# A graph network's three GCN layers: flags and edge weights of a chunk in PSUM, the bias by a TensorE product, one VectorE operation per table row chunk, and the last ReLU moved beside the scatter

## What was changed

Flags `AS` (one buffer in place of two) and edge weights `ew_p` of a chunk are put into PSUM by ScalarE, one chunk ahead, where flags alone were put into SBUF two chunks ahead. `sdT` holds, per chunk and slot, the square root of the degree; a TensorE product of it with `bmat` (the bias in 14 diagonal blocks) is accumulated with the product of the sums, so that `relu(dis * (z + b/dis)) * dis` becomes `max(z', 0) * dis2` in one VectorE operation, with `dis2 = dis * dis`. To make room in PSUM, the transposed sums and their product are handled in two parts (4 and 3 tiles), the dense blocks have one transpose buffer (`pT`) in place of two in the first two layers, and the third layer has one buffer for its last product (`pR[1]`) in place of two. In the third layer a chunk's rows are stored without bias, ReLU and x1; the last stage loads x1 as `EA` and does these with two more VectorE operations per chunk, and its statistics and bias stand in PSUM. The diff, cut:

```diff
-        AS = sb("AS", [P, 2, D, C1])
...
+        bmat = sb("bmat", [C, 2, W])
+        dis2 = deg
+        sdT = sb("sdT", [C, 2, P])
...
-        pT, pR = (ps[:, 4, :], ps[:, 5, :]), (ps[:, 6, :], ps[:, 7, :])
-        pM = pT[1]
-        TR1 = flat[:, 0:W]
-        HS1 = flat[:, 1024:1024 + W].rearrange("p (t f) -> p t f", f=D)
+        TR1 = ps[:, 0, :]
+        HS = flat[:, 512:512 + W]
+        HS3 = HS.rearrange("p (t f) -> p t f", f=D)
+        SL = pT = ps[:, 3, :]
+        pR = ps[:, 4, :], ps[:, 5, :]
+        pM = pR[0]
+        AS = flat[:, 3072:3072 + D * C1].rearrange("p (f t) -> p f t", t=C1)
+        ew_p = flat[:, 3072 + D * C1:3072 + D * C1 + C]
+        est_p = ps[:, 6, 0:4 * C].rearrange("p (i t) -> p i t", t=C)
+        b2_p = ps[:, 6, 64:64 + D]
...
                 def load(k, b, free=None):
                     if free is not None:
                         need(S["l_pre"], CH * l + free)
-                        if l == 2:
-                            need(S["l_y"], CH * l + free)
+                        if l < 2:
+                            need(S["l_tr"], (k + (CH * l - 1)) * 2)
                     sp.dma_start(XD[:, b], tab_slots(l, k)).then_inc(l_in[b], 16)
-                    if l == 2:
-                        sp.dma_start(EA[:, b], slots(x1_dram, k)).then_inc(l_in[b], 16)
+                    if l < 2:
+                        sp.dma_start(sdT[:, b, :], sdT_dram[bass.ds(k * C, C), :]).then_inc(l_in[b], 16)
...
+                sp.dma_start(EA[:, b], slots(x1_dram, k)).then_inc(l_in[b], 16)
...
+            last.then_inc(S["srcT_ps"], 1)
+            for i in range(4):
+                n = min(P, T - i * P)
+                last = tr(ps[0:n, 6, i * P:(i + 1) * P], first[:, i * P:i * P + n], ident[:, :])
             last.then_inc(S["srcT_ps"], 1)
...
-                def gcn(k, b):
+                def sums_T(b, q0, q1):
+                    for q in range(q0, q1):
+                        last = tr(TR1[:, (q - q0) * P:(q - q0 + 1) * P], PR[:, b, 2 * q:2 * q + 2, :].rearrange("p t f -> p (t f)"),
+                                  ident[:, :])
+                    last.then_inc(S["l_tr"], 1)
+
+                def bias_rows(b, c0, c1):
+                    mm(HS[:, c0:c1], lhsT=sdT[:, b, :], rhs=bmat[:, l, c0:c1], start=True, stop=False,
+                       skip_group_check=True)
+
+                def products(b, q0, q1):
+                    for q in range(q0, q1):
+                        last = mm(HS[:, q * P:(q + 1) * P], lhsT=TS[0][:, b, q, :], rhs=Wb[:, :], start=(l == 2), stop=True,
+                                  skip_group_check=True)
+                    return last
+
+                def gcn(k, b, half):
                     at = CH * l + k
                     pe.wait_ge(S["l_pre"], at + 1)
-                    if not (isinstance(k, int) and at < 1):
-                        pe.wait_ge(S["l_ev"], at)
-                    pairs_T(TR1, PR[:, b], S["l_tr"])
-                    pe.wait_ge(S["l_ev"], at + 1)
-                    if not (isinstance(k, int) and at < 1):
-                        pe.wait_ge(S["l_zfree"], at)
-                    for q in range(7):
-                        last = mm(HS1[:, 2 * q:2 * q + 2, :].rearrange("p t f -> p (t f)"), lhsT=TS[0][:, b, q, :],
-                                  rhs=Wb[:, :], start=True, stop=True)
-                    last.then_inc(S["l_z"], 1)
+                    since(S["l_ev"], at * 2)
+                    sums_T(b, 0, 4)
+                    since(S["l_y"], at)
+                    if l < 2:
+                        pe.wait_ge(l_in[b], l * 2 * HALF + (half + 1) * 32)
+                        bias_rows(b, 0, 512)
+                        bias_rows(b, 512, W)
+                    pe.wait_ge(S["l_ev"], at * 2 + 1)
+                    sums_T(b, 4, 7)
+                    products(b, 0, 4)
+                    pe.wait_ge(S["l_ev"], at * 2 + 2)
+                    products(b, 4, 7).then_inc(S["l_z"], 1)
...
+                        since(S["b_ev"], at)
+                        pairs_T(pT, DI[:, s % RING], S["b_tr"], np_, r // 2)
...
-                        since(S["c_u"], m - 3)
+                        since(S["c_u"], m - 2)
                         for q in range(r2 // 2):
-                            last = mm(pR[b2][0:np2, q * P:(q + 1) * P], lhsT=H_T[:, b2, q * P:q * P + np2], rhs=center2[:, :],
+                            last = mm(pR[1][0:np2, q * P:(q + 1) * P], lhsT=H_T[:, b2, q * P:q * P + np2], rhs=center2[:, :],
                                       start=True, stop=True)
...
-                def flags(k, b):
+                def flags(k):
                     at = CH * l + k
-                    if not (isinstance(k, int) and at < 2):
-                        act.wait_ge(S["l_scan"], at - 1)
+                    since(S["l_scan"], at)
                     nc.scalar.sem_inc(S["turn"], 1)
-                    fn(AS[:, b, :, 1:C1], same[:, bass.ds(k * C, C)].unsqueeze(1).to_broadcast([P, D, C]),
-                       ACT.Copy).then_inc(S["l_as"], 1)
-
-                def gcn(k, b, more=True):
+                    fn(AS[:, :, 1:C1], same[:, bass.ds(k * C, C)].unsqueeze(1).to_broadcast([P, D, C]), ACT.Copy)
+                    fn(ew_p, ew[:, bass.ds(k * C, C)], ACT.Copy).then_inc(S["flags_in"], 1)
+
+                def gcn(k, b):
                     at = CH * l + k
-                    act.wait_ge(S["l_tr"], at + 1)
-                    if not (isinstance(k, int) and at < 2):
-                        act.wait_ge(S["l_z"], at - 1)
-                    fn(TS[0][:, b].rearrange("p q m -> p (q m)"), TR1, ACT.Copy).then_inc(S["l_ev"], 1)
-                    if more:
-                        flags(k + 2, b)
-
-                flags(0, 0)
-                flags(1, 1)
+                    if not isinstance(k, int) or k + 1 < CH:
+                        flags(k + 1)
+                    since(S["l_z"], at - 1)
+                    for h, (q0, q1) in enumerate(((0, 4), (4, 7))):
+                        act.wait_ge(S["l_tr"], at * 2 + h + 1)
+                        fn(TS[0][:, b, q0:q1, :].rearrange("p q m -> p (q m)"), TR1[:, 0:(q1 - q0) * P], ACT.Copy).then_inc(S["l_ev"], 1)
+
+                flags(0)
...
+            for l in range(2):
+                last = tt(bmat[:, l, :].rearrange("p (t f) -> p t f", f=D), over_rows(b_bc[l][0:C, :], C, C), repeat(ident[0:C, 0:C], D),
+                          ALU.mult)
...
-            do(v.memset(AS[:, :, :, 0:1], 0.0))
+            do(tt(dis2[:, :], dis[:, :], dis[:, :], ALU.mult))
...
-                    tt(B[:, 0:D, 1:C1].rearrange("p f t -> p t f"), GX[:, b], repeat(ew[:, cs], D), ALU.mult).then_inc(S["l_gfree"], 1)
+                    dve.wait_ge(S["flags_in"], at + 2)
+                    tt(B[:, 0:D, 1:C1].rearrange("p f t -> p t f"), GX[:, b], repeat(ew_p, D), ALU.mult).then_inc(S["l_gfree"], 1)
                     dve.wait_ge(S["l_gfree"], at + 1)
-                    dve.wait_ge(S["l_as"], at + 1)
-                    v.tensor_tensor_scan(SS[:, b2, 0:D].rearrange("p f t -> p (f t)"), AS[:, b2].rearrange("p f t -> p (f t)"),
+                    v.tensor_tensor_scan(SS[:, b2, 0:D].rearrange("p f t -> p (f t)"), AS.rearrange("p f t -> p (f t)"),
                                          B[:, 0:D].rearrange("p f t -> p (f t)"), 0.0, ALU.mult, ALU.add).then_inc(S["l_scan"], 1)
                     dve.wait_ge(S["l_scan"], at + 1)
-                    dve.wait_ge(l_in[b2], l * HALF + (half + 1) * (32 if l == 2 else 16))
+                    dve.wait_ge(l_in[b2], (l * 2 * HALF) + (half + 1) * (32 if l < 2 else 16))
                     dve.wait_ge(l_out[0][b2], l * HALF + half * 16)
-                    if not (isinstance(k, int) and at < 2):
-                        dve.wait_ge(S["l_tr"], at - 1)
+                    since(S["l_tr"], (at - 1) * 2)
                     tt(PR[:, b2], SS[:, b2, 0:D, 1:C1].rearrange("p f t -> p t f"), XD[:, b2], ALU.add).then_inc(S["l_pre"], 1)
 
                 def rows_of(k, b, j):
                     b2, half, cs, at = b % 2, j * 2 + b // 2, bass.ds(k * C, C), CH * l + k
-                    if not (isinstance(k, int) and k == 0):
-                        dve.wait_ge(S["l_y"], at)
                     dve.wait_ge(S["l_z"], at + 1)
-                    tt(U[:, :, :], HS1, repeat(dis[:, cs], D), ALU.mult).then_inc(S["l_zfree"], 1)
-                    dve.wait_ge(S["l_zfree"], at + 1)
-                    do(tt(U[:, :, :], U[:, :, :], over_rows(b_bc[l][:, :], C), ALU.add))
                     dve.wait_ge(l_out[1][b2], l * HALF + half * 16)
                     if l < 2:
-                        stt(out=Y0[:, b2], in0=U[:, :, :], scalar=0.0, in1=repeat(dis[:, cs], D), op0=ALU.max,
-                            op1=ALU.mult).then_inc(S["l_y"], 1)
+                        stt(out=Y0[:, b2], in0=HS3, scalar=0.0, in1=repeat(dis2[:, cs], D), op0=ALU.max, op1=ALU.mult).then_inc(S["l_y"], 1)
                     else:
```

(131 more changed lines are left out.)

## What the kernel has to compute

```python
N, E, D, H = 100000, 50000, 64, 4          # nodes, edges (sorted by dst), width, heads

def attention(x, edge_attr, src, dst, ...):          # first block
    hn = (x @ W_node).reshape(N, H, 16)
    he = (edge_attr @ W_edge).reshape(E, H, 16)
    logits = leaky_relu(w_k[src] + w_q[dst] + w_e, 0.01)
    attn = softmax of logits over the edges of one dst
    out = segment_sum(hn[src] * attn, dst, N)
    return out + bias + x

def gcn_conv(h, W, b):                               # self loops of weight 1 are added to the edges
    deg = segment_sum(ew, col, N)
    dis = where(deg > 0, rsqrt(deg), 0)
    msg = (h @ W)[row] * (dis[row] * ew * dis[col])
    return segment_sum(msg, col, N) + b

x = layernorm(x + attention(x, ...))
h = gcn_conv(x, W0, b0)
h = gcn_conv(relu(h), W1, b1)
h = relu(gcn_conv(relu(h), W2, b2))
return layernorm(x + h)                              # all float32
```

## Baseline

| | us |
|---|---|
| median of 3 runs | 3525.28 (3520.43 to 3525.4) |
| profiled execution | 3523.12 (span 3521.3) |
| GpSimd busy over the span | 2624.1 (75%) |
| VectorE | 2066.9 (59%) |
| TensorE matmul / weight load | 1514.2 (43%) / 1357.8 (39%) |
| ScalarE | 1152.7 (33%) |
| first layer, 1140 to 1712: GpSimd, VectorE, TensorE busy | 442.89, 303.51, 270.29 |
| third layer, 2370 to 2980: GpSimd, VectorE, TensorE busy | 457.06, 451.81, 353.46 |
| scatter, 2990 to 3520: GpSimd, VectorE busy | 404.70, 132.14 |
| first layer, from one chunk's first VectorE operation to the next (1535.07 to 1555.76) | 20.69 |

### Profiler output for the unedited kernel

How to read it: one execution, slowest core, us unless ns; L and a number is a source line. 1 busy time by engine, 2 the same in 40 slices (tenths; PEclk the granted TensorE clock), 3 DMA queues, 4 the chain that set the end, 5 groups by cost and what they waited for, 6 DMA issues and landing times.

```text
span 3521.3 us, 42360 instructions
## 1 busy us (share of the span) xinstructions
PE 1514.2 (43%) x10013; PEld 1357.8 (39%) x10013; DVE 2066.9 (59%) x3800; ACT 1152.7 (33%) x2488; POOL 2624.1 (75%) x2458
## 2 busy tenths in 40 slices
PE   3666655445452355445345444444666564000000
PEld 3565655444452354444334444433544443000000
DVE  6877875878786455555345555536777776422220
ACT  3666664444442222222122222223444443100000
POOL 7777777777773777887477778747878883777777
PEclk9999996666665767776677776767888887555555
DMA  5777764444443455555445555545767664211110
GB/s 151 225 211 220 217 179 117 146 138 146 141 129 105 146 183 184 179 168 177 132 146 180 189 176 168 183 162 172 248 238 240 239 237 165 61 46 40 46 40 19
DMA packets 289965, 553.43 MB, mean 157 GB/s; under 512 B 64951, under 2 KB 72221, under 8 KB 289854
## 3 DMA queue, kind: packets, MB, share of 16 engines
q1 hardware_dynamic: 214270, 477.45, 39.0%
q0 software_dynamic: 75584, 74.78, 10.8%
HBM read 308.98 MB, written 245.67 MB: 158 GB/s over the span
## 4 chain that ended last, share of the span: by engine, by line
POOL 46%; issue 15%; DMA 6%; DVE 2%; PE 1%; POOLq 1%; ACT 0%; SPq 0%; DVEq 0%; ACTq 0%
POOL GX L605 34%; POOL out_rows L649 11%; DMA GX<-tab_dram,ix 5%; POOL G L605 0%; POOLq L649 0%; POOL ix L567 0%; PE ps L860 0%; DMA pre_dram<-PR 0%; DVE UU L1531 0%; DVE UU L1529 0%; DVE SS L1515 0%; DMA tab_dram<-yrow,seam_i 0%; DVE B L1512 0%; DMA prow<-pre_dram,seam_i 0%; DVE SS L1399 0%
## 5 line engine op out<-in xcount | busy, mean ns | idle before, releaser
L605 POOL DMA_INDIRECT GX<-tab_dram,ix x1176 | 1381.2, 1175 | 354.0 <-issue 341.5
L649 POOL DMA_INDIRECT out_rows<-G,ix x392 | 399.7, 1020 | 171.4 <-issue 117.2
L605 POOL DMA_INDIRECT G<-in_x,ix x392 | 434.1, 1107 | 118.0 <-issue 116.9
L605 POOL DMA_INDIRECT GX<-in_x,ix x392 | 378.7, 966 | 118.2 <-issue 115.1
L1069 ACT ACTIVATE rows_sb<-DH 128x512 f32<-128x512 f32 x196 | 122.0, 622 | 610.5 <-DVE DH L1482 610.5
L727 PE MATMUL ps<-ident,PR 128*128 128x128 f32 x980 | 196.2, 363 | 284.7 <-ACT PR L983 276.6
L1511 DVE COPY B<-SS 128x64 f32<-128x64 f32 x84 | 20.5, 244 | 501.4 <-DMA GX<-tab_dram,ix 501.4
L727 PE MATMUL ps<-ident,G 128*128 128x128 f32 x1564 | 268.6, 301 | 47.8 <-DMA G<-tab_dram 41.9
L727 PEld LDWEIGHTS ps<-ident,PR 128*128 128x128 f32 x980 | 165.5, 193 | 295.8 <-issue 203.3
L877 PE MATMUL ps<-W0b,TS 128*128 128x128 f32 (+1 forms) x782 | 142.5, 342 | 283.3 <-DVE DH L1482 283.3
L877 PE MATMUL ps<-W1b,TS 128*128 128x128 f32 (+1 forms) x782 | 141.3, 340 | 282.2 <-DVE DH L1482 282.2
(11 more groups left out here) (276 smaller groups left out, 4263.6 us busy)
## 6 DMA issues: line engine op xcount, KB each, us to landing
tab_dram<-rows_sb SPq DMA_DIRECT2D x291, 256.0 KB, 5.2
G<-tab_dram SPq DMA_DIRECT2D x291, 256.0 KB
tab_dram<-Y SPq DMA_DIRECT2D x84, 448.0 KB, 2.7
IN<-tab_dram SPq DMA_DIRECT2D x84, 448.0 KB, 6.2
pre_dram<-PR SPq DMA_DIRECT2D x84, 448.0 KB
IN<-srcT_dram SPq DMA_DIRECT2D x98, 256.0 KB
G<-in_x SPq DMA_DIRECT2D x97, 256.0 KB
rows_sb<-tab_dram SPq DMA_DIRECT2D x97, 256.0 KB
```

Source lines behind the costliest of these rows:

```text
L605: nc.gpsimd.indirect_dma_start(out=buf[:, b, t, :], out_offset=None, in_=table, in_offset=bass.IndirectOffsetOnAxis(ap=ix[:, b, t:t + 1], ...
L649: nc.gpsimd.indirect_dma_start(out=out, out_offset=bass.IndirectOffsetOnAxis(ap=ix2[:, b, t:t + 1], axis=0), in_=OB[:, b, t, :], in_offset ...
```

## A guess before measuring

The prediction took GpSimd's one-by-one indirect row transfers as the bound. Gains of 123 (first two layers), 48 (third) and 17 (scatter) less 5 (setup) make 183 us, so 3342 us, range 3285 to 3410.

## Timing with the edit

The edit saved 6.2% of the run time.

The changed kernel takes 3305.57 us (median of 4 runs, 3300.7 to 3311.42) against 3525.12 us; the ratio is 0.9381, 95% interval 0.9363 to 0.9399, so 220 us or 6.2% less. The profiled execution's span is 3301.7 us, 219.6 less than before.

| from the first indirect transfer of a stage to that of the next | before | after | difference |
|---|---|---|---|
| start to the first layer | 1118.43 | 1120.40 | +2.0 |
| first layer | 617.18 | 548.72 | -68.5 |
| second layer | 614.29 | 550.08 | -64.2 |
| third layer | 643.84 | 569.05 | -74.8 |
| scatter, to the end | 527.56 | 513.45 | -14.1 |

The account below looks back on a forecast made before the run.

Parts of the forecast that it names:

- The main cause: Gathers in the layers: VectorE with two SBUF operands keeps GpSimd from SBUF until it ends; excess 87 us per layer.
- GpSimd as the pace: Where the change acts: GpSimd issues indirect row transfers one by one, hardly waiting for data; 376 gathers took 440.1 us.
- What remains: Each chunk: only the sum keeps two SBUF operands, so about 0.9 us of its gather's stretch stays.
- First two layers: Gathers of 56 chunks: 2.2 us less per chunk, 123 us gained.
- Third layer: Gathers there: two-SBUF normalisation products stay and the product has a single buffer; 1.7 us less per chunk, 48 us.
- Scatter and setup: Scatter: one stretched row in 14 loses 0.6 us, 17 us over 28 chunks; setup costs perhaps 5 us.
- The slower way out: Layers' chunks: TensorE and ScalarE become the pace, 21.5 us a chunk instead of 20.7; about 3590 us; slower, chance 0.04.

## Review

### Why the prediction was right, and which term was mis-sized

The forecast was 3342 us with a range of 3285 to 3410; the kernel takes 3305.57.

**The main cause.** GpSimd's gathers and scatter transfers became shorter, because VectorE's operations beside them no longer take both operands from SBUF. The 1176 gathers fell from 1381.2 to 1186.1 us, 195 of the 220 us gained, with their count and GpSimd's idle time before them unchanged. Shown by runs: with the flags and the edge weights put back into SBUF, and nothing else changed, the gathers took 1310.9 us and the kernel 3434.94; two more operations per chunk left the gathers at 1184.5 us with an operand in PSUM and brought them to 1244.3 with both in SBUF; with the one remaining sum of a chunk given a PSUM operand they reached 944 ns in the first two layers, the length of an undisturbed one. For the scatter's 14 us only the traces speak: before, 24 of its 392 transfers took over 1.05 us, and all of these began during operations with two SBUF operands; after, none takes over 1.03.

The Trainium skill (SBUF — State Buffer, "Who interferes with whom") says that a VectorE instruction with two SBUF inputs contends with a GpSimd instruction that reads SBUF, and that one with at most one SBUF input, outside the two-port modes, does not. The runs agree: a gather takes its row numbers `ix` from SBUF, and one begun under the scan took 1.94 us with both inputs in SBUF and 0.94 with one in PSUM.

**GpSimd as the pace: right.** The prediction took each microsecond off the gathers as one off the time. In the first two layers 62.0 us less of gathering per layer (the mean of 456.7 - 393.5 and 455.3 - 394.4) stands against 66.3 us less of stage; the rest is a shorter wait of GpSimd behind the layer's last gather.

**What remains: right.** The prediction left one stretched gather per chunk of the first two layers, under the sum of the scan's result and the own row, at about 0.9 us. Measured there: 393.5 + 394.4 - 784 x 0.944 = 48 us over 56 chunks, 0.85 per chunk.

**First two layers.** Forecast 123 us, measured 132.7. The gathers gave 124.1, the 2.2 per chunk that were forecast. The term missed the ends of the layers: behind the last gather GpSimd waited 30.9 and 29.5 us for the last sums before, 25.6 and 26.0 after, 8.8 us in all.

**Third layer: the mis-sized term.** Forecast 48 us, as 1.7 per chunk, because its normalisation keeps products with two SBUF operands and its last product has a single buffer; measured 74.8, of which 71.0 are gathers (469.2 - 398.2), 2.5 per chunk. Two things were misjudged, by some 0.4 us a chunk each. The excess there was larger before than in the other layers (469.2 - 392 x 0.944 = 99 us, 3.5 per chunk, where 3.1 were taken for every layer). And less of it remained (398.2 - 392 x 0.944 = 28 us, 1.0 per chunk, where the forecast left 1.4), as the normalisation's products cost little: with the own rows' sum taken out of the way they stretched the layer's gathers by only 25 ns each, about 10 us in the layer. The single buffer did not slow the gathers: GpSimd's waits before them are the same 118.0 us.

**The dropped row operations matter in two ways.** The change drops two per chunk, and the prediction counted them as two-SBUF operations taken away. But in the third layer they also are VectorE's time: with two operations put in again, an operand in PSUM, the kernel took 3357.47 us, 49 more, although the gathers as a whole did not change, because GpSimd waited 44 us longer behind the last gather for VectorE to catch up. Flags and weights back in SBUF cost the gathers 124.8 us, two more two-SBUF operations 58.2; together 183 of their 195, and no run put both back at once. That the times of these two runs, 126 and 90 us more, come to nearly the 220 gained is in part chance: neither has the scatter's 14 us in it, and the 90 hold 29 us of waiting behind the last gather (79.6 against 50.3), of which the kernel before had only 4 (54.1).

**Scatter and setup.** Forecast 17 us gained in the scatter and 5 lost in the setup; measured 14.1 gained and 2.0 lost. The two operations added per chunk there did fit into VectorE's idle time: after the first rows GpSimd hardly waits for VectorE.

**The slower way out** was that the single transpose buffer and the product in two halves would make TensorE and ScalarE the pace, at 21.5 us a chunk. It did not occur: a chunk of the first layer takes 19.6 us on average (548.72 / 28, the layer's end included), GpSimd's idle time between its gathers did not grow, and VectorE still waited 219.2 us for them there.

### What to carry to other kernels

Where GpSimd issues indirect transfers one after the other and sets the pace, look in the timeline for instructions longer than their shortest, and at which VectorE operation ran at that moment and where its operands lay; one operand in PSUM gave the transfer its 0.94 us back, at the same length of the VectorE operation (the scan took 2158 ns before and 2156 after). Even a small operand that is broadcast counts as one: with the 14 edge weights of a partition in SBUF the gather beside their product took 1.61 us, with them in PSUM 0.94. Before counting on the whole gain, check the next engine in each stage: the third layer had too little idle VectorE time to take two more operations.

### What was not expected

VectorE is nearly the pace of the third layer after the change: it waits 68.8 us in all for gathers there, against 219.2 in the first layer, and 2.2 us more of VectorE's work per chunk moved the kernel's end by 49 us.

The contention was one-sided. The Trainium skill (SBUF — State Buffer, "SBUF: two separate sides") says that whichever of the two starts first gets the shared ports for the whole instruction and the other fully blocks. A gather that came first was indeed not held up: one begun at 1460.01 in the changed kernel took 0.94 us although the sum of two SBUF operands began at 1460.25. But no delay of VectorE was seen: that sum took 1.67 us. Of the 84 sums in the changed kernel 62 begin while a gather that started first is running, and they take 1683 ns on average, as do the other 22; with an operand in PSUM the sum takes 1678. Here the measurement decides, for these operations and these transfers.
